# Building the score operands of heads 0 and 1 in place, and normalising the expert slots after attention

## The chip, the cores and the metric

The kernel runs on the 8 cores of one Trainium2 chip. Each core takes one batch entry of 512 tokens with 256 features and does the whole layer for it; nothing is exchanged between cores. The time is that of the device for one execution, in microseconds, on the slowest core. Three runs of the kernel before gave 269.8 us in the median (269.24 to 271.11).

## The reference

```
scaling = 1/sqrt(16); 16 heads; Q, K, V = x @ W.T, each head 32 wide
Q1, Q2 = split(Q); K1, K2 = split(K)                # two branches of 16 features per head
A1 = where(causal, Q1 @ K1.T * scaling, -inf)       # A2 the same with Q2, K2
attn = softmax(A1) - lam * softmax(A2)              # lam: one number per head
O = attn @ V;  O = O / sqrt(mean(O*O) + eps) * rms_scale * 0.2
x = layernorm(x + concat(O) @ Wo.T)
# soft mixture of 8 experts, 128 slots each
xn = rmsnorm(x, norm_gamma);  sn = rmsnorm(slot_embeds, slot_norm_gamma)
logits = xn @ sn.T                                   # tokens x experts x slots
dispatch = softmax over tokens; combine = softmax over all slots
slots = dispatch.T @ xn;  h = gelu(slots @ w1 + b1);  eo = h @ w2 + b2
x = layernorm(x + combine @ eo)
```

## The kernel before

Sixteen heads stand in four groups of four (`HG`, `GH`). Each head's scores are made for both branches and for four query tiles of 128 rows against the 128 to 512 keys that the causal mask leaves. That work is cut in five units per head (`S_UNITS`), written S(h,u) below. For each unit TensorE makes the scores (L533) and adds the mask (L543), VectorE reduces the row extreme (L989, L993), and ScalarE takes the exponential with its row sum (L770). Four PSUM banks hold units, so TensorE can be at most four units ahead of ScalarE. One head later the two branches are combined by VectorE (L1014) and GpSimd (L870, L874), TensorE transposes the result (L556), ScalarE or VectorE copies it out (L778, L999), and from head 6 on TensorE multiplies it with V (L576).

The scores need more than single-pass precision. Each of Q and K is split in a rounded high part and a low rest, and a "stack" holds the parts of one branch below each other, so that one pass over 64 rows sums high times high, high times low and low times high. Q's stack is block diagonal over the two branches (`q_stack`, 128 x 2 x 4 x 512), K's is `k_stack` (128 x 4 x 512). TensorE projects a whole group at once: two weight matrices of 128 columns (b = 0 for Q, b = 1 for K), each in four matmuls of 256 columns, the steps Q0, Q1, Q2, QK (L506). ScalarE writes the high part into `stage` (step QH, L753) and VectorE the low rest (QL, L949 and L952). The parts then have to change partitions, and that is done through DRAM: SyncE's queue writes both parts of `stage` to `qk_scr` (L458, 256 KB each) and, when both matrices of the group are written, reads them back in 8 DMAs into `q_stack` and `k_stack` (`load_stack`, L448, together 1.5 MB). A group's first score unit waits for all 8.

The order of all of this is one list, `ORDER`, made by `attention_order`; each engine walks through the list and issues its own part of every step. An engine that waits at one step does nothing of the later ones. The list begins with the projections of groups 0 and 1 (with `SS`, the squares of the expert slots on VectorE, L963, and their norms on GpSimd, L861), then V of the four key tiles (V on TensorE, L514; VE on ScalarE, L759), then `NS` (the slots divided by their norm, VectorE, L973) and `SN`, `SE` (their transposes, L522, and the copies to `sn_t`, L759). Then the score loop: three units of scores ahead, then E(h,u), S three units later, and what is placed at slot (h,u). Groups 2 and 3 are projected in the loop, during heads 1 to 5. `NH` and `NL` split the transposed slots in high and low parts on GpSimd during heads 8 to 15 (L891, L893).

SyncE's queue follows the list too: the writes and reads of group 0, those of group 1, then 4.9 MB of weights and constants that are needed later (L468 to L471), then those of groups 2 and 3. Transfers on this queue are served in the order of issue. Attention ends in a written-out list: the last heads' transposes, the output product (L611), the layer norm (L1059 to L1072), and the expert part, whose first step makes logits with the slots' high and low parts (L639 to L644, the list `MIX`).

Of the kernel before, what the change touches and what calls it, by code (L numbers as in the profile page):

```python
# [30 lines left out]
P = 128  # L31
# [45 lines left out]

def attention_order():
# [52 lines left out]
    for n, (_, h, u) in enumerate(scores):  # L131
# [10 lines left out]
        ("SQ", 0, 0), ("PV", q, 1), ("PV", q, 3), ("PV", q, 2), ("WR", 3, 0), ("WO", 0, 0), ("OC", q, 0), ("OS", q, 0),  # L142
        ("RW", p, 0), ("MS", q, 0), ("RT", p, 0), ("MR", q, 0), ("WO", 0, 1), ("RX", p, 0), ("RW", q, 0), ("RT", q, 0),
        ("WO", 1, 0), ("WO", 1, 1), ("RX", q, 0), ("WO", p, 0), ("WO", p, 1), ("WO", q, 0), ("WO", q, 1)]
# [3 lines left out]
MISC = [x for x in ORDER if x[0] in ("QK", "V", "SN", "MS", "RT")]  # L148
# [16 lines left out]
def layer(nc, t, out):  # L165
    ctx = ExitStack()
    with ctx:
# [20 lines left out]
        sn_t = keep("sn_t", [P, DC, E * S])  # L188
# [9 lines left out]
        powers = keep("powers", [P, 2, 16])  # L198
        inv_sum2 = keep("inv_sum2", [P, H, NT])
# [52 lines left out]
        slot_raw, a = place("slot_raw", [P, E, D], top[0] - 4 * PAIRS * (2 * (P_SLOTS - 1) + AT_SLOTS - 3))  # L252
        slot_n, a = place("slot_n", [P, E, D], a)
        slot_gamma, a = place("slot_gamma", [P, D], a)
        lam_in, a = place("lam_in", [P, 2, 2, H, DH], a)
# [4 lines left out]

        at = stack_at
# [7 lines left out]
        sn_lo, _ = place("sn_lo", [P, DC, E * S], sn_at, F32R)  # L269
# [940 lines left out]
```

## Time and profile before

| | us |
|---|---|
| median of three runs | 269.8 |
| the profiled execution, whole | 269.3 |
| its span, first to last instruction, slowest core | 267.5 |
| spans of the eight cores | 263.4 to 267.5 |
| TensorE busy | 217.8 (81%) |
| VectorE busy | 204.8 (77%) |
| ScalarE busy | 161.5 (60%) |
| GpSimd busy | 94.2 (35%) |

The profiled execution lies 0.5 us under the median, and 1.8 us of it lie outside the span. No engine is busy all the time, so shares alone name no bound: the kernel goes through stages, and each is read from what ends its waits. L-numbers are lines of the kernel before. PE is TensorE, PEld its weight load, DVE VectorE, ACT ScalarE, POOL GpSimd, SPq the issues of SyncE's queue. An fp32 matmul or weight load stands in the trace as two records.

### The profile page before, as it was taken

To read this page: it belongs to the slowest core of one execution; us is meant where nothing else is said; L and a number is where in the kernel's file an instruction comes from. 1 tells how busy PE (TensorE), PEld (TensorE's weight loads), DVE (VectorE), ACT (ScalarE), POOL (GpSimd) and SP (SyncE) were. 2 spreads that over 40 slices of the span, in tenths; PEclk is the share of its full clock that TensorE was granted. 3 is DMA by queue.
4 is the path that set the end of the run, shared out by engine and by line. 5 is a ranking of instruction groups with operands and counts; after the bars stand their busy time and mean duration, and the time that the engine had idled before them with its cause. 6 is when DMAs were issued, how large, how long until landed. Compare 5 with 4: busy or idle time off the path is not lost.

```text
span 267.5 us, 4086 instructions; the slowest of 8 cores (263.4 to 267.5 us)
## 1 busy us (share of the span) xinstructions
PE 217.8 (81%) x1400; PEld 168.3 (63%) x1400; DVE 204.8 (77%) x401; ACT 161.5 (60%) x455; POOL 94.2 (35%) x113
## 2 busy tenths in 40 slices
PE   0596847988779779697967886999899799999991
PEld 0482434655446546365645664777899799899990
DVE  2061647887897999899994347685799999999965
ACT  1011547678889998779974104783956399795200
POOL 5009101222434576946667018000000019185004
PEclk9999785899968999959997997999999999999996
DMA  6958959995960930000069920000019688000002
GB/s 93 370 160 209 134 165 196 276 390 214 177 184 11 180 59 1 1 2 0 1 221 300 322 104 0 0 1 0 2 50 330 250 315 310 6 2 0 2 0 78
DMA packets 10964, 34.24 MB, mean 128 GB/s; under 512 B 1600, under 2 KB 2624, under 8 KB 8640
## 3 DMA queue, kind: packets, MB, share of 16 engines
q1 hardware_dynamic: 10080, 31.17, 41.0%
q10 hardware_dynamic: 864, 2.82, 3.1%
q8 instruction: 11, 0.18, 0.3%
q14 instruction: 9, 0.07, 0.1%
HBM read 29.26 MB, written 4.72 MB: 127 GB/s over the span
## 4 chain that ended last, share of the span: by engine, by line
DVE 39%; PE 27%; DMA 15%; ACT 11%; issue 3%; POOL 3%; SPq 0%; POOLq 0%; DVEq 0%; ACTq 0%
DMA qk_scr<-stage 8%; DVE prob L1014 6%; DVE neg_max L993 6%; ACT prob L770 6%; DVE w_lo L1119 5%; DMA w_qk<-in_w_qk 3%; DMA k_stack<-qk_scr 3%; DVE h_hi L1111 3%; DVE max_run L1123 3%; DVE h_lo L1112 2%; PE psum L576 2%; POOL inv_rms L902 2%; PE psum L506 2%; PE psum L533 2%; PE psum L556 2%
## 5 line engine op out<-in xcount | busy, mean ns | idle before, releaser
L770 ACT ACTIVATE prob<-psum,neg_max 128x512 f32<-128x512 f32 (+3 forms) x128 | 66.9, 547 | 18.0 <-DVE neg_max L993 17.0
L533 PE MATMUL psum<-k_stack,q_stack 128*128 128x512 f32 (+3 forms) x128 | 43.8, 415 | 18.0 <-ACT prob L770 14.5
L993 DVE TENSOR_REDUCE neg_max<-psum 128x1 f32<-128x384 f32 (+1 forms) x96 | 43.9, 498 | 6.6 <-PE psum L543 5.7
L533 PEld LDWEIGHTS psum<-k_stack,q_stack 128*128 128x128 f32 x128 | 23.6, 216 | 34.2 <-ACT prob L770 29.8
L870 POOL TENSOR_TENSOR prob<-prob,weight 128x128 f32<-128x128 f32 (+1 forms) x32 | 15.9, 517 | 59.2 <-DVE weight L1008 59.2
L556 PE MATMUL psum<-ident,prob 128*128 128x128 f32 x160 | 28.6, 301 | 3.2 <-DVE prob L1014 2.3
L686 PE MATMUL psum<-slots_t,w 128*128 128x128 f32 x256 | 30.0, 275 | 0.9 <-ACT slots_t L814 0.9
L686 PEld LDWEIGHTS psum<-slots_t,w 128*128 128x128 f32 x256 | 29.3, 192 | 1.2 <-issue 1.2
L1014 DVE SCALAR_TENSOR_TENSOR prob<-prob,weight 128x512 f32<-128x512 f32 (+1 forms) x32 | 28.9, 942 | 0.0
L770 ACT ACTIVATION_READ_ACCUMULATOR prob<-psum,neg_max 128x1 f32 x128 | 28.9, 226 | 0.0
L506 PE MATMUL psum<-x_t,w_qk 128*128 128x256 f32 x64 | 20.1, 441 | 10.0 <-DMA w_qk<-in_w_qk 10.0
L778 ACT ACTIVATE attn_t<-psum 128x512 f32<-128x512 f32 (+1 forms) x42 | 22.7, 543 | 4.3 <-PE psum L556 4.2
L556 PEld LDWEIGHTS psum<-ident,prob 128*128 128x128 f32 x160 | 20.6, 156 | 4.8 <-ACT attn_t L778 2.4
L543 PE MATMUL psum<-mask_b,ident_b 128*128 128x256 bf16 (+1 forms) x80 | 22.9, 286 | 0.0
L842 ACT ACTIVATE w_hi<-w 128x1024 fp32r<-128x1024 f32 x16 | 16.1, 1057 | 9.6 <-PE psum L699 7.4
L1119 DVE TENSOR_TENSOR w_lo<-w,w_hi 128x1024 fp32r<-128x1024 f32 x16 | 21.4, 1381 | 0.2 <-ACT w_hi L842 0.2
L824 ACT ACTIVATE h_sb<-psum,b_sb 128x128 f32<-128x128 f32 x64 | 17.9, 373 | 5.5 <-PE psum L686 5.5
L506 PEld LDWEIGHTS psum<-x_t,w_qk 128*128 128x128 f32 x64 | 13.0, 226 | 11.3 <-DMA w_qk<-in_w_qk 10.0
L697 PE MATMUL psum<-w_hi,h_hi 128*128 128x256 f32 x64 | 18.7, 293 | 0.7 <-DVE h_lo L1112 0.6
L698 PE MATMUL psum<-w_lo,h_hi 128*128 128x256 f32 x64 | 18.1, 283 | 0.0
L699 PE MATMUL psum<-w_hi,h_lo 128*128 128x256 f32 x64 | 18.1, 283 | 0.0
L874 POOL TENSOR_TENSOR prob<-prob 128x384 f32<-128x384 f32 x16 | 16.3, 1021 | 1.3
(140 smaller groups left out, 460.9 us busy)
## 6 DMA issues: line engine op xcount, KB each, us to landing
w<-in_w SPq DMA_DIRECT2D x16, 1024.0 KB, 8.7
qk_scr<-stage SPq DMA_DIRECT2D x16, 256.0 KB
q_stack<-qk_scr SPq DMA_DIRECT2D x8, 256.0 KB, 5.5
k_stack<-qk_scr SPq DMA_DIRECT2D x8, 256.0 KB, 6.4
slot_raw<-in_slot ACTq DMA_DIRECT2D x1, 1024.0 KB, 12.4
q_stack<-qk_scr SPq DMA_DIRECT2D x8, 128.0 KB, 4.9
k_stack<-qk_scr SPq DMA_DIRECT2D x8, 128.0 KB, 7.1
b_sb<-in_b SPq DMA_DIRECT2D x1, 1024.0 KB, 10.6
```

Of the source, the lines that this page charges most:

```text
L506: last = mm(misc_bank(n)[:, cols], w_qk[:, a, b, c, :], x_t[:, c, cols], start=c == 0, stop=c == DC - 1)
L533: mm(s_bank(n)[:, col:col + KEYS[qt]], q_stack[hg % 2][:, branch, a % GH, P * qt:P * qt + P], k_stack[hg % 2][:, a % GH, 0:KEYS[qt]], star ...
L543: mm(out, ident_b[:], mask_b[:, 0:blocks, :], start=False, stop=True, skip_group_check=True)\
L556: last = nc.tensor.transpose(t_bank(n)[:, col + P * (qt - j):col + P * (qt - j) + P], prob[a % P_SLOTS][:, 0, P_COL[qt] + P * j:P_COL[qt] ...
L686: last = mm(h_bank(n)[:, S * q:S * q + S], w1_sb[k][:, c, P * hc:P * hc + P], slots_t[:, c, S * e:S * e + S], start=c == 0, stop=c == DC - 1)
L697: mm(eo_bank(e), hi, w2_hi[e % 2][:, hc, :], start=hc == 0, stop=False)
L698: mm(eo_bank(e), hi, w2_lo[k][:, hc, :], start=False, stop=False)
L770: last = ac(prob[a % P_SLOTS][:, branch, P_COL[qt]:P_COL[qt] + KEYS[qt]], s_bank(n)[:, col:col + KEYS[qt]], ACT.Exp, scale=-1.0, bias=neg_ ...
L778: ac(attn_t[a % AT_SLOTS][:, T_AT[b]:T_AT[b] + T_SIZE[b]], t_bank(n)[:, 0:T_SIZE[b]], ACT.Copy).then_inc(trans_free[n % 2], 1)
L993: last = v.tensor_reduce(neg_max[:, a, branch, qt:qt + 1], s_bank(n)[:, col:col + KEYS[qt]], AX.X, ALU.min)
L1014: last = v.scalar_tensor_tensor(p1, p2, weight2[:, a, qt:qt + 1], p1, ALU.mult, ALU.add)
L1119: v.tensor_tensor(w2_lo[e % W_SLOTS][:, 4 * k:4 * k + 4, :], w2, w2_hi[e % 2][:, 4 * k:4 * k + 4, :].bitcast(F32), ALU.subtract).then_inc( ...
```

## The change

Heads 0 and 1 (`DIRECT` = 2) no longer take the trip through DRAM. A second weight tensor `w_dir` holds, for each of these heads and for Q and K, the head's columns of both branches repeated four times (`COPIES`), so that one projection puts four copies of every feature where the stack wants its parts (step DP). ScalarE rounds the copies that shall be high parts into `dir_part`, with a scale per row that is zero on the others (DH); VectorE subtracts that from the projection and writes the stack (DL): rows with scale zero get the high part or the rest as their place asks. Group 0's trip carries heads 2 and 3 alone. Group 0's own projections follow behind the direct ones, its K matrix behind the first four score units. Group 1's projections move from ahead of the loop to heads 1 and 2, group 2's to heads 2 and 3, group 3's to heads 5 and 6, V to heads 4 and 5.

The slots: `SS` and `NS` move to the written-out list after head 15. ScalarE divides the slots by their norms (8 copies with a scale), the first half is transposed behind the output product and the second behind the second logits step of `MIX`, and ScalarE and VectorE split high and low straight from PSUM, with the gamma as a scale per row. GpSimd's NH and NL are gone, and so are the slots' 1 MB and the gamma's 128 KB from the head of the kernel; the slots are fetched after head 11's scores. The weights of expert 3 are fetched when the slots' transposes are done, since they lie over them.

```diff
+DIRECT, COPIES = 2, 4
-    first, second = ([(kind, hg, b) for b in range(2) for kind in ("Q0", "Q1", "Q2", "QK", "QH", "QL")] for hg in range(2))
-    order = first + [("SS", 0, 0)] + second + [(kind, j, 0) for j in range(NT) for kind in ("V", "VE")]
-    order += [("NS", 0, 0)] + [(kind, n // 2, n % 2) for n in range(SN_PIECES) for kind in ("SN", "SE")]
+    order = [("MB", 0, 0), ("DP", 0, 1), ("DH", 0, 1), ("DP", 0, 0), ("DH", 0, 0), ("DL", 0, 1), ("DL", 0, 0)]
+    order += [(kind, 0, 0) for kind in ("Q0", "Q1", "Q2", "QK", "QH", "QL")]
...
+    for kind, u in (("Q0", 0), ("Q1", 0), ("Q2", 0), ("QK", 0), ("QH", 0), ("QL", 1)):
+        at(0, u, kind, 0, 1)
+    for b in (1, 0):
+        at(0, 1, "DP", 1, b)
+        at(0, 1, "DH", 1, b)
+        at(0, 3 - b, "DL", 1, b)
+    for hg in range(1, HG):
         for b in range(2):
-            for kind, u in (("Q0", 1), ("Q1", 2), ("Q2", 3), ("QK", 4), ("QH", 5), ("QL", 6)):
-                at(2 * hg - 3 + b, u, kind, hg, b)
+            for kind, u in (("Q0", 0), ("Q1", 1), ("Q2", 2), ("QK", 3), ("QH", 4), ("QL", 5)):
+                h = (1, 2, 5)[hg - 1] + b
+                at(h + u // NU, u % NU, kind, hg, b)
+    for j in range(NT):
+        at(4, j, "V", j, 0)
+        at(4, j + 1, "VE", j, 0)
...
 SyncE's queue
+                sp.dma_start(w_dir[:, 0], t["w_dir"][:, 0]).then_inc(dir_in[0], 16)
+                sp.dma_start(row_scale[:], t["row_scale"]).then_inc(rows_in, 16)
+                sp.dma_start(mask[:], t["mask"]).then_inc(mask_in, 16)
                 sp.dma_start(w_qk[:, 0], t["w_qk"][:, 0]).then_inc(first_in, 16)
+                sp.dma_start(w_dir[:, 1], t["w_dir"][:, 1]).then_inc(dir_in[1], 16)
                 sp.dma_start(w_qk[:, 1:], t["w_qk"][:, 1:]).then_inc(qk_in, 16)
-                sp.dma_start(mask[:], t["mask"]).then_inc(mask_in, 16)
+                    heads = slice(DIRECT, GH) if hg == 0 else slice(0, GH)
+                        skip = 2 * DIRECT if a == 0 else 0
...
+                sp.wait_ge(scores_ready, s_seq(GH * (HG - 1) - 1, NU - 1) + 1)
+                sp.dma_start(slot_n[:], t["slot"]).then_inc(slot_in, 16)
...
 TensorE
+                    elif kind == "DP":
+                        for c in range(DC):
+                            last = mm(misc_bank(n), w_dir[:, a, b, c, :], x_t[:, c, :], start=c == 0, stop=c == DC - 1)
+                        if a < DIRECT and b == 0:
+                            for part in range(2):
+                                pe.wait_ge(*misc_read(misc("DP", a, part)))
+                        elif a % GH == (DIRECT if hg == 0 else 0) and b == 0:
                             pe.wait_ge(stack_in[hg % 2], 16 * N_LOADS * (hg // 2 + 1))
...
 ScalarE
+                        ac(dir_part[:, b, :], misc_bank(m), ACT.Copy, scale=row_scale[:, b:b + 1]).then_inc(dir_ready, 1)
+                            last = ac(slot_n[:, e], slot_n[:, e], ACT.Copy, scale=slot_sq[:, 2, e:e + 1])
...
 VectorE
+                            last = v.tensor_tensor(k_stack[0][:, a, :], misc_bank(m), dir_part[:, b, :].bitcast(F32), ALU.subtract)
+                            for k in range(2):
+                                rows = slice(64 * k, 64 * k + 64)
+                                last = v.scalar_tensor_tensor(q_stack[0][rows, k, a, :], misc_bank(m)[rows], -SCALE,
+                                                              dir_part[rows, b, :].bitcast(F32), ALU.mult, ALU.subtract)
...
+                def slot_low(c, half_e):
+                    dve.wait_ge(sn_high, DC * half_e + c + 1)
+                    v.scalar_tensor_tensor(sn_lo[:, c, part], sn_bank(c), slot_gamma[:, c:c + 1],
+                                           sn_hi[:, c, part].bitcast(F32), ALU.mult, ALU.subtract).then_inc(sn_split, 1)
```

## Rows read from the trace of the kernel before

**Rows 1.** The page's part 4: the chain that ended last, by engine.
```profile
DVE 39%; PE 27%; DMA 15%; ACT 11%; issue 3%; POOL 3%; SPq 0%; POOLq 0%; DVEq 0%; ACTq 0%
```
**Rows 2.** The chain in order of time, first 37 us: start us, us, what.
```profile
0.74 9.21 DMA w_qk<-in_w_qk
10.00 5.81 PE psum L506 x16
...
17.24 9.05 DMA qk_scr<-stage
...
27.59 8.93 DMA k_stack<-qk_scr
```
**Rows 3.** Timeline (start, us, engine, line), 13 to 37 us, projections.
```profile
13.82 0.60 ACT L753 ACTIVATE stage<-psum 128x512 fp32r<-128x512 f32 x1 [7.19 <-PE psum L506]
14.45 0.69 DVE L949 SCALAR_TENSOR_TENSOR stage<-psum,stage 128x512 fp32r<-128x512 f32 x1 [11.45 <-ACT stage L753]
15.83 0.60 ACT L753 ACTIVATE stage<-psum 128x512 fp32r<-128x512 f32 x1 [1.42 <-PE psum L506]
...
19.09 5.31 PE L514 MATMUL psum<-w_v,x_t 128*128 128x512 f32 x12
```
**Rows 4.** Timeline of ScalarE: the first exponentials of heads 0 to 4, 6, 7, 8.
```profile
37.90 0.69 ACT L770 ACTIVATE prob<-psum,neg_max 128x512 f32<-128x512 f32 x1 [3.54 <-DVE neg_max L993]
...
44.23 0.69 ACT L770 ACTIVATE prob<-psum,neg_max 128x512 f32<-128x512 f32 x1 [1.04 <-DVE neg_max L993]
...
49.49 0.69 ACT L770 ACTIVATE prob<-psum,neg_max 128x512 f32<-128x512 f32 x1 [1.09 <-DVE neg_max L993]
...
56.72 0.69 ACT L770 ACTIVATE prob<-psum,neg_max 128x512 f32<-128x512 f32 x1 [0.39 <-DVE neg_max L993]
...
63.64 0.69 ACT L770 ACTIVATE prob<-psum,neg_max 128x512 f32<-128x512 f32 x1
...
78.13 0.69 ACT L770 ACTIVATE prob<-psum,neg_max 128x512 f32<-128x512 f32 x1 [0.39 <-DVE neg_max L993]
...
83.99 0.69 ACT L770 ACTIVATE prob<-psum,neg_max 128x512 f32<-128x512 f32 x1
...
89.62 0.69 ACT L770 ACTIVATE prob<-psum,neg_max 128x512 f32<-128x512 f32 x1 [0.20 <-DVE neg_max L993]
```
**Rows 5.** SyncE's queue: the reads of group 1's stacks.
```profile
38.81 1.73 SPq L448 DMA_DIRECT2D q_stack<-qk_scr  x4
41.56 1.72 SPq L448 DMA_DIRECT2D k_stack<-qk_scr  x4
```
**Rows 6.** Windows: us, busy of PE, PEld, DVE, ACT, POOL, PEclk, DMA share, GB/s.
```profile
40.00:45.00 5.00, 3.18 (x10) 1.86 (x9) 3.45 (x10) 3.08 (x14) 0.00 (x0) 0.50 1.00 196
...
87.00:96.00 9.00, 7.37 (x56) 4.72 (x55) 8.99 (x20) 8.41 (x31) 5.80 (x8) 1.00 0.90 174
```
**Rows 7.** Timelines: VectorE's combination alone, and beside GpSimd's split of the slots.
```profile
82.03 1.27 DVE L1014 SCALAR_TENSOR_TENSOR prob<-prob,weight 128x512 f32<-128x512 f32 x2
...
98.09 1.77 DVE L1014 SCALAR_TENSOR_TENSOR prob<-prob,weight 128x512 f32<-128x512 f32 x2
...
98.38 1.07 POOL L891 CAST sn_hi<-sn_t 128x512 fp32r<-128x512 f32 x1
```
**Rows 8.** Groups of the first 40 us: slot squares and slot transposes, busy and mean.
```profile
L963 DVE CUSTOM_DVE_ANT_0 slot_n<-slot_raw 128x256 f32<-128x256 f32 x8 | 2.8, 421 | 0.0
...
L522 PE MATMUL psum<-ident,slot_n 128*128 128x128 f32 x16 | 1.9, 275 | 0.3 <-DVE slot_n L973 0.3
```
**Rows 9.** Timelines past attention: where VectorE, ScalarE wait, and the output product.
```profile
148.84 0.69 DVE L1018 COPY o_sb<-psum 128x512 f32<-128x512 f32 x1 [2.95 <-PE psum L576]
...
153.82 5.35 PE L611 MATMUL psum<-w_o,on 128*128 128x256 f32 x24
...
159.58 0.51 ACT L796 ACTIVATE xn<-xn,small 128x256 f32<-128x256 f32 x1 [7.70 <-POOL small L907]
...
160.24 0.41 PE L623 MATMUL psum<-ident,xn 128*128 128x128 f32 x2 [1.07 <-ACT xn L796]
```

More of the change, by code:

```diff
@@ L250, in layer @@
         assert a <= base + 4 * (DC * N + HG * 2 * DC * P + DC * HD)
[L252 to L255, printed above, removed]
+        dir_part, a = place("dir_part", [P, 2, N], top[0] - 4 * PAIRS * (2 + AT_SLOTS - 3), F32R)
+        w_dir, a = place("w_dir", [P, DIRECT, 2, DC, P], a)
+        lam_in, a = place("lam_in", [P, 2, 2, H, DH], top[0] - 4 * PAIRS)
         lam_dot, a = place("lam_dot", [P, 2, H], a)
         assert a <= top[0], (a, top[0])
+        slots_at = stack_at + 2 * 4 * 2 * GH * N
+        slot_n, _ = place("slot_n", [P, E, D], slots_at)
         at = stack_at
@@ L386, in layer @@
         sl_bank = lambda b: psum[:, 6 + b, :]
+        sn_bank = lambda c: psum[:, 6 + c, :]
         h_bank = lambda n: psum[:, n % 2, :]
@@ L446, in load_stack @@
                             rows = slice(64 * m + DH * k, 64 * m + DH * (k + parts.stop - parts.start))
-                            stack = (q_stack[hg % 2][rows, m], k_stack[hg % 2][rows])[b]
-                            sp.dma_start(stack.bitcast(F32), view[m, DH * parts.start:DH * parts.stop])\
+                            stack = (q_stack[hg % 2][rows, m, heads], k_stack[hg % 2][rows, heads])[b]
+                            sp.dma_start(stack.bitcast(F32), view[m, DH * parts.start:DH * parts.stop, heads])\
                                 .then_inc(stack_in[hg % 2], 16)
@@ L490, in _, with slot_transposes @@
                 mm = nc.tensor.matmul
+                def slot_transposes(c, half_e):
+                    for e in range(4):
+                        last = nc.tensor.transpose(sn_bank(c)[:, P * e:P * e + P],
+                                                   slot_n[:, 4 * half_e + e, P * c:P * c + P], ident[:])
+                    last.then_inc(sn_ready, 1)
                 for kind, a, b in ORDER:
@@ L879, in _ @@
                             g.tensor_tensor(eps_sum[:, hg], eps_sum[:, hg], sums, ALU.mult).then_inc(eps_ready, 1)
[L880 to L893 removed]
+                    elif kind == "SS":
+                        pool.wait_ge(slot_squares, 1)
+                        g.tensor_tensor(slot_sq[:, 1], slot_sq[:, 0], half[:, 0:E], ALU.pow).then_inc(slot_norms, 1)
                     elif kind == "MR":
@@ L970, in _ @@
                                               ALU.max, ALU.mult))
-                        chain(v.reciprocal(slot_sq[:, 2], slot_sq[:, 1]))
-                        for e in range(E):
-                            last = v.scalar_tensor_tensor(slot_n[:, e], slot_raw[:, e], slot_sq[:, 2, e:e + 1],
-                                                          slot_gamma[:], ALU.mult, ALU.mult)
-                        last.then_inc(slots_normed, 1)
+                        v.reciprocal(slot_sq[:, 2], slot_sq[:, 1]).then_inc(slots_inv, 1)
                     elif kind == "LD":
@@ L1181, in layouts @@
         "rms_col": np.tile(rms_scale, GH)[:, None], "gamma": over_rows(norm_gamma),
-        "slot_gamma": over_rows(slot_norm_gamma), "slot": slot_embeds.transpose(1, 0, 2),
+        "slot_gamma": slot_norm_gamma.reshape(DC, P).T,
+        "w_dir": qk[:, 0].reshape(P, 2, DC, GH, 2, 1, DH)[:, :, :, :DIRECT].repeat(COPIES, axis=5)
+        .transpose(0, 3, 1, 2, 4, 5, 6).reshape(P, DIRECT, 2, DC, P),
+        "row_scale": np.where([(rows // DH % COPIES) // 2 == 1, rows // DH % 2 == 1], [[-SCALE], [1.0]], 0.0)
+        .T.astype(np.float32), "slot": slot_embeds.transpose(1, 0, 2),
         "w1": w1.reshape(E, DC, P, HID).transpose(0, 2, 1, 3), "w2": w2.reshape(E, HC, P, D).transpose(0, 2, 1, 3),
```

134 lines of the change are left out of this document (80 added, 54 removed).

## The prediction

> **What bounds the kernel now.** I read the chain of waits by engine first: VectorE has 39% of it, TensorE 27%, transfers 15% [rows 1]. Transfers are no engine's busy time, so 15% of the span is time in which the cores mostly stand. The chain in order of time says where: weights until 10.00 us, projections of group 0 until 15.8, then 9.05 us for the writes to DRAM and 8.93 us for the reads back [rows 2]. The first exponential starts at 37.90 us after 3.54 us of idle time on ScalarE [rows 4]. What is removed must come from these 37 us; what is moved goes into the score loop. There I read the first exponential of each head: heads with a projection set in them start 7.2 and 6.9 us apart (49.49 to 56.72 to 63.64), head 7 without one takes 5.6 (83.99 to 89.62) [rows 4]. So the loop has little free time where the change wants to put more work, and a set costs about 1.3 us of a head's period.
>
> **Step 1, the first scores.** The direct K projection waits for x and 256 KB of weights at the head of the queue, as the first projection did, so it starts at 10.0 again [rows 2]. It streams 2 x 512 columns in fp32 as a set does in 4 x 256. A set took 3.8 us (10.00 to 13.82) and the next 2.0 (to 15.83) [rows 2, 3]. So K is projected at 13.8 and Q at 15.8; ScalarE's copy (0.60) ends at 16.4. VectorE writes the Q stack in two instructions of 64 rows. No row shows such a form; from below, half of the 128-row form, 0.35 each; from above, the full 0.69 [rows 3]; I take 0.65, as an instruction's columns, not its rows, are the same. The stack stands at 17.7. TensorE's set for heads 2 and 3 lies beside it. First scores at 17.8; VectorE does QL (0.69) first, then the first reduction at 19.1; the first exponential comes at 19.8 instead of 37.90 [rows 4]: **-18.1 us**. The mask and identity, waited for ahead of VectorE's stream, now stand third and second in their queues and are hidden by the 13.8 us.
>
> **Step 2, head 0 gets longer.** Before, head 1 began 6.3 us after head 0 [rows 4]. Now K of heads 2 and 3 is projected from 19.5 to 21.4, then one unit of scores, the direct K of head 1 to 23.7 and Q to 25.4. ScalarE has the copies of these ahead of E(0,2), so that unit starts at 26.1; its three last units need 1.0 each, lambda and its VectorE steps 0.7, the first reduction of head 1 0.7. Head 1 begins at 30.7, 10.9 after head 0: **+4.6**. Lead left: 13.5.
>
> **Step 3, heads 2 and 3 through DRAM.** Their last part is staged near 22.8. The trip before took 18 us from there (9.05 + 8.93) [rows 2] with twice the bytes and other loads around it: the upper end. From below: 0.75 MB of reads at the 174 GB/s that the last group's reads show [rows 6], 4.5 us, with about 3 us for the write ahead. I take 9, so 32; the scores of head 2 are wanted by 34.6 (head 2 at 30.7 + 5.3 = 36.0, less a reduction). Nothing is lost, and 6 us would be at the upper end.
>
> **Step 4, one more set.** Group 1 now goes through heads 1 and 2, and group 2 begins beside it: one set above what heads 2 and 3 had: **+1.3** [rows 4]. Head 3 begins at 43.8, and head 4 would begin at 51.4.
>
> **Step 5, the new wait.** Group 1's last part is staged at 44.0, just behind head 3's first reduction. SyncE then issues the write, and the reads from 44.7. A group reads 1.5 MB: between 87 and 96 us the queue moved 9.0 us x 174 GB/s = 1.57 MB with the DMA engines 0.90 busy, which is one whole group [rows 6]; group 1's own reads were issued from 38.81 on, the K part only at 41.56, when its write had landed [rows 5]. I take 9.3 us: the stacks are full at 54.0. TensorE stands at S(4,0) from about 46.5, and behind it in its stream stand head 2's transposes, group 2's last set and all of V; ScalarE can finish head 3, VectorE too. After 54.0 come S(4,0), half a set, S(4,1), a transpose, half a set, then ScalarE's high copy and E(4,0): 3.0 us, so 57.0 instead of 51.4: **+5.6**. Between the ends: no wait if the reads took 4 us; +7 if K's write holds the reads back by 1.5. The trip was hidden before behind V, the slots and heads 0 to 3.
>
> **Step 6, V in the loop.** V cost nothing ahead of the loop; three of its four tiles took 5.31 us at 2.4 GHz, so four take 7.1 [rows 3], and the four copies on ScalarE hide beside them. All stand between S(4,3) and S(5,2). With TensorE's scores and transposes there, about 6 us, the stream needs 13.1 us from 54.0 to S(5,2); ScalarE then reaches head 6 at 72.5, 15.5 us after head 4, where 14.5 stood before (63.64 to 78.13) [rows 4]: +1.0, because TensorE's lead of three units covers the rest. That is at full clock. Between 40 and 45 us TensorE was granted 0.50, that is 1.2 GHz, after it had stood for most of the reads [rows 6]; it stands again from 46.5 to 54. From below no low stretch, from above the whole stretch of 13 us low, of which half is lost. Work as dense as V's speaks for the lower end: I take 4 us low, +2 on top: **+3.0**.
>
> **Step 7, group 3 later.** Its two sets now lie in heads 5 to 7, whose periods were free of them [rows 4]: 2 x 1.3 = **+2.6**. Group 2's writes queue behind the 4.9 MB of later weights, as before; they and its reads end near 80, and head 8 wants them at 86: nothing.
>
> **Step 8, the slots leave GpSimd.** VectorE's combination takes 1.27 us alone and 1.77 with GpSimd's rounding of the slots beside it [rows 7]. Four such overlaps are 2.0; half of them on the path: **-0.9**. The Trainium skill, "SBUF — State Buffer", on the shared port pair, says that a VectorE instruction with two operands from SBUF and a GpSimd one block each other for the whole instruction; by that rule four of 1.07 would give back up to 4.3, and the row shows half a microsecond each.
>
> **Step 9, the slots past attention.** The squares on VectorE are 2.8 us [rows 8] in an idle time of 2.95 [rows 9]: nothing left over. The 8 scaled copies on ScalarE, 0.51 each from the nearest form, 4 us, lie in 7.70 us of idle time; 8 transposes of 1.0 us (half of 16 in 1.9) fit into TensorE's 1.07 [rows 8, 9]. The two high copies stand ahead of `xn`: +0.2. The second half stands in the logits steps, where TensorE has hardly a gap: 1.0 for its 8 transposes: together **+1.2**. If the covers fail, VectorE's squares and two low parts come to +2.
>
> **Sum** against the profiled execution: 269.3 - 18.1 + 4.6 + 1.3 + 5.6 + 3.0 + 2.6 - 0.9 + 1.2 = 268.6. The median of the runs is 0.5 above that execution, so **269.1 us**.
>
> **Rivals.** *The second trip is short* (0.28). For it: nothing else is in the queue when group 1 reads, while group 1's reads before had the end of its own writes beside them [rows 5]. Against it: the last group, equally alone, shows the 9 us. If 1.5 MB took 5.6, the wait of step 5 shrinks by 3.7: 265.4. The Trainium skill, "DMA: Bandwidth & Descriptors", gives a fit of about 2 us and bytes over 436 GB/s for one transfer; by that page 1.5 MB would be here in 5.6 us.
>
> *TensorE stays slow through V* (0.24), the slower side. The place is S(4,0) to S(5,2); the price is half of some 12.6 us at the low clock, 6.3 where I have 2: +4.3, 273.4. It decides if the granted clock is still 0.50 when V of the second tile starts. For it: before, the clock stayed at 0.50 over all of 40 to 45 with TensorE at work for 3.18 of 5.00 us [rows 6]. Against: V is dense work. The Trainium skill, "TensorE: Matmul & The Clock Gate", Part 1, says that an idle engine falls to half rate and activity lifts it; the rows agree on the fall.
>
> *The first scores are no earlier by 18* (0.03): mask, identity or row scales late, or w_qk behind w_dir; 6 us lost, about 275.
>
> My forecast has 0.42, other mishaps 0.03. A measurement here tells about 1% from no change, 2.7 us: faster means under 267.1, slower over 272.5. Faster: 0.28 and 0.04 of the forecast's spread, 0.32. Slower: 0.24 and 0.03 less 0.01 that falls inside, 0.26. Same: 0.42. The range runs from beyond the first rival to beyond the second, 264.3 to 273.8; the forecast's own is 266.5 to 271.5.
>
> **What would show it.** First exponential near 19.8; head 1 10 to 11 us later; a wait of SyncE's reads ahead of S(4,0), with TensorE idle for 6 us or more; head 4 at 57; V between 57 and 68 with the clock beside it; head 8 near 88 to 89; VectorE's combination at 1.3 in heads 8 to 11; logits one us longer. If head 4 begins before 53 or V is done before S(4,0), my steps 5 and 6 are wrong.

## The result

The changed kernel takes 274.73 us in the median of four runs (273.72 to 275.87), the kernel before on the same chip 269.52 (269.03 to 271.11). The ratio is 1.0166, with a 95% interval of 1.0119 to 1.0213: the change makes the kernel 1.7% slower. The forecast was 269.1 us, and its range ended at 273.8. (The medians of the kernels below are over all their executions; the ratios leave out those in which one die ran at a lower clock, and experiments 9 and 11 have no ratio for that reason.)

The page of the changed kernel, first its head, then part 4, the chain by engine, then a group of part 5 (busy us, mean ns, idle us before it with what ended most of it):

```profile
span 272.9 us, 4129 instructions; the slowest of 8 cores (267.9 to 272.9 us)
...
PE 220.2 (81%) x1416; PEld 169.1 (62%) x1416; DVE 205.1 (75%) x403; ACT 167.5 (61%) x467; POOL 84.2 (31%) x105
...
DVE 33%; PE 32%; ACT 18%; DMA 8%; issue 4%; POOL 3%; SPq 0%; POOLq 0%; DVEq 0%; ACTq 0%
...
L573 PE MATMUL psum<-k_stack,q_stack 128*128 128x512 f32 (+3 forms) x128 | 44.7, 426 | 27.6 <-DMA k_stack<-qk_scr 15.9
```

Transfers had 15% of the chain [rows 1] and now have 8%, so what was to be removed was removed. But one wait for `k_stack` stands in the last line with 15.9 us. The chain in order of time, up to that wait (start us, us, what):

```profile
0.74 6.46 DMA w_dir<-in_w_dir
7.24 6.53 PE psum L549 x8
13.79 0.69 ACT dir_part L810
14.51 0.68 DVE q_stack L1023
...
41.02 0.70 DVE stage L1003
...
41.80 5.61 DMA qk_scr<-stage
...
48.75 10.81 DMA k_stack<-qk_scr
59.61 0.80 PE psum L573
```

The two transfers of the start, 9.05 and 8.93 us [rows 2], are gone from the first 37 us and have come back between 41.8 and 59.6 with 5.61 and 10.81: group 1's trip. It was hidden before. The first exponentials show what that does (ScalarE's timeline, heads 0 to 6; rows 4 hold rows of the same kind before):

```profile
17.72 0.69 ACT L832 ACTIVATE prob<-psum,neg_max 128x512 f32<-128x512 f32 x1 [1.60 <-DVE neg_max L1055]
...
28.46 0.69 ACT L832 ACTIVATE prob<-psum,neg_max 128x512 f32<-128x512 f32 x1 [1.05 <-DVE neg_max L1055]
...
34.48 0.68 ACT L832 ACTIVATE prob<-psum,neg_max 128x512 f32<-128x512 f32 x1
...
41.30 0.75 ACT L832 ACTIVATE prob<-psum,neg_max 128x512 f32<-128x512 f32 x1
...
63.93 0.68 ACT L832 ACTIVATE prob<-psum,neg_max 128x512 f32<-128x512 f32 x1
...
74.01 0.68 ACT L832 ACTIVATE prob<-psum,neg_max 128x512 f32<-128x512 f32 x1
...
79.24 0.76 ACT L832 ACTIVATE prob<-psum,neg_max 128x512 f32<-128x512 f32 x1
```

Core 3 is the slowest core after, core 0 was before [rows 4]. On core 3 itself heads 0, 3, 4, 6, 8 and 12 began at 34.6, 53.4, 60.3, 76.3, 87.2 and 113.0 before and begin at 17.7, 41.3, 63.9, 79.2, 92.6 and 119.2 now. That gives a ledger of one core: start −16.9; head 0 +4.3; heads 1 and 2 +0.5; **head 3 +15.7**; heads 4 and 5 −0.7; heads 6 and 7 +2.5; heads 8 to 11 +0.7; head 15 to the first logits −1.3; logits to the expert matmuls +0.6; together +5.4, of 5.6 between that core's spans. At head 3 the lead was still 12.1 us. One head later it was a deficit of 3.7, and it stayed one.

Two entries of this ledger flatter the change. Before, core 3 had a granted TensorE clock of 0.79 over heads 4 and 5 and of 0.86 from head 15 to the logits, and needed 16.0 and 33.9 us there; core 1 at 0.96 and 1.00 needed 14.7 and 30.3. By the medians of the eight cores heads 4 and 5 cost 1.2 us instead of gaining 0.7, and the way from head 15 to the expert matmuls, 54.3 before and 57.0 after, costs 2.7 instead of gaining 0.7. Head 3 stays the largest entry by far, with +14.7.

The waits of the stretch from 40 to 80 us (engine, tile and line, what was waited for: us in total, times, longest) show who stood still, and SyncE's queue shows why:

```profile
PE psum L573 <- DMA k_stack<-qk_scr: 15.9, 1, 15.9
...
ACT attn_t L840 <- PE psum L596: 14.1, 1, 14.1
```

```profile
34.61 7.76 SPq L481 DMA_DIRECT2D qk_scr<-stage  x4
42.47 2.87 SPq L470 DMA_DIRECT2D q_stack<-qk_scr  x4
47.42 1.76 SPq L470 DMA_DIRECT2D k_stack<-qk_scr  x4
49.23 0.42 SPq L491 DMA_DIRECT2D w_o<-in_w_o  x1
```

K's last part is staged at 41.7, its write to DRAM has landed at 47.4, when the reads of K's stack are issued, and S(4,0) starts at 59.61: 17.9 us for the trip, 12.2 of them from the first K read (15.6 to 17.9 on the eight cores, 16.8 in the median). ScalarE waits not for scores but at a copy of head 2's transposes, which stand behind S(4,0) on TensorE. Windows (us, busy of PE, PEld, DVE, ACT, POOL, PEclk, DMA share, GB/s) through the wait:

```profile
44.00:47.00 3.00, 0.00 (x0) 0.00 (x0) 3.00 (x7) 3.00 (x12) 1.96 (x3) 1.00 0.94 232
47.00:50.00 3.00, 0.00 (x0) 0.00 (x0) 0.87 (x2) 1.39 (x5) 0.00 (x0) 0.51 1.02 147
50.00:53.00 3.00, 0.00 (x0) 0.00 (x0) 0.00 (x0) 0.00 (x0) 0.00 (x0) 0.50 1.05 150
53.00:56.00 3.00, 0.00 (x0) 0.00 (x0) 0.00 (x0) 0.00 (x0) 0.00 (x0) 0.50 1.11 128
56.00:59.00 3.00, 0.00 (x0) 0.00 (x0) 0.00 (x0) 0.00 (x0) 0.00 (x0) 0.50 1.00 130
59.00:62.00 3.00, 2.39 (x7) 1.48 (x8) 0.69 (x1) 0.00 (x0) 0.00 (x0) 0.50 1.05 377
62.00:65.00 3.00, 3.00 (x16) 2.62 (x15) 0.79 (x2) 1.65 (x4) 0.00 (x0) 0.64 1.03 427
65.00:68.00 3.00, 3.00 (x13) 1.71 (x12) 3.00 (x9) 2.10 (x7) 1.40 (x3) 1.00 1.01 415
```

For nine us no engine works at all, and the 16 DMA engines are busy throughout at 128 to 150 GB/s. From 59 on, when the weights flow, the same busy share moves 377 to 427.

### The profile page after: what moved, and what is told of

Read it like the earlier page. It is cut to its first block, busy times and chain, and to the rows that moved or that the text cites. A ratio compares the mean times of both kernels' runs of the same rounds, so it can differ in the third digit from the quotient of the medians.

```text
span 272.9 us, 4129 instructions; the slowest of 8 cores (267.9 to 272.9 us)
## 1 busy us (share of the span) xinstructions
PE 220.2 (81%) x1416; PEld 169.1 (62%) x1416; DVE 205.1 (75%) x403; ACT 167.5 (61%) x467; POOL 84.2 (31%) x105
## 4 chain that ended last, share of the span: by engine, by line
DVE 33%; PE 32%; ACT 18%; DMA 8%; issue 4%; POOL 3%; SPq 0%; POOLq 0%; DVEq 0%; ACTq 0%
ACT prob L832 11%; DVE w_lo L1191 5%; DMA k_stack<-qk_scr 4%; PE psum L573 3%; DVE prob L1076 3%; DVE h_hi L1183 3%; DVE max_run L1195 3%; PE psum L596 3%; PE psum L555 3%; ACT attn_t L840 2%; DVE neg_max L1055 2%; DVE h_lo L1184 2%; PE psum L616 2%; PE psum L549 2%; DMA w_dir<-in_w_dir 2%
## 5 line engine op out<-in xcount | busy, mean ns | idle before, releaser
L832 ACT ACTIVATE prob<-psum,neg_max 128x512 f32<-128x512 f32 (+3 forms) x128 | 67.4, 556 | 14.6 <-DVE neg_max L1055 12.2
L573 PE MATMUL psum<-k_stack,q_stack 128*128 128x512 f32 (+3 forms) x128 | 44.7, 426 | 27.6 <-DMA k_stack<-qk_scr 15.9
L1055 DVE TENSOR_REDUCE neg_max<-psum 128x1 f32<-128x384 f32 (+1 forms) x96 | 44.6, 500 | 16.6 <-PE psum L583 15.6
L573 PEld LDWEIGHTS psum<-k_stack,q_stack 128*128 128x128 f32 x128 | 23.8, 214 | 42.4 <-ACT prob L832 17.5
L932 POOL TENSOR_TENSOR prob<-prob,weight 128x128 f32<-128x128 f32 (+1 forms) x32 | 15.9, 517 | 88.5 <-DVE weight L1070 88.5
L840 ACT ACTIVATE attn_t<-psum 128x512 f32<-128x512 f32 (+1 forms) x42 | 22.7, 543 | 18.2 <-PE psum L596 17.9
L832 ACT ACTIVATION_READ_ACCUMULATOR prob<-psum,neg_max 128x1 f32 x128 | 30.0, 235 | 0.0
L1076 DVE SCALAR_TENSOR_TENSOR prob<-prob,weight 128x512 f32<-128x512 f32 (+1 forms) x32 | 26.8, 877 | 0.0
L541 PE MATMUL psum<-x_t,w_qk 128*128 128x256 f32 x64 | 20.7, 434 | 0.7 <-DVE stage L1000 0.4
L888 ACT ACTIVATE h_sb<-psum,b_sb 128x128 f32<-128x128 f32 x64 | 17.9, 373 | 5.5 <-PE psum L731 5.5
L549 PE MATMUL psum<-x_t,w_dir 128*128 128x512 f32 x16 | 10.1, 791 | 7.2 <-DMA w_dir<-in_w_dir 7.2
```

Source lines behind the costliest of these rows:

```text
L541: last = mm(misc_bank(n)[:, cols], w_qk[:, a, b, c, :], x_t[:, c, cols], start=c == 0, stop=c == DC - 1)
L573: mm(s_bank(n)[:, col:col + KEYS[qt]], q_stack[hg % 2][:, branch, a % GH, P * qt:P * qt + P], k_stack[hg % 2][:, a % GH, 0:KEYS[qt]], star ...
L832: last = ac(prob[a % P_SLOTS][:, branch, P_COL[qt]:P_COL[qt] + KEYS[qt]], s_bank(n)[:, col:col + KEYS[qt]], ACT.Exp, scale=-1.0, bias=neg_ ...
L840: ac(attn_t[a % AT_SLOTS][:, T_AT[b]:T_AT[b] + T_SIZE[b]], t_bank(n)[:, 0:T_SIZE[b]], ACT.Copy).then_inc(trans_free[n % 2], 1)
L1055: last = v.tensor_reduce(neg_max[:, a, branch, qt:qt + 1], s_bank(n)[:, col:col + KEYS[qt]], AX.X, ALU.min)
L1076: last = v.scalar_tensor_tensor(p1, p2, weight2[:, a, qt:qt + 1], p1, ALU.mult, ALU.add)
```

## The experiments

Theory: the loss is the wait at S(4,0), and its length is that of group 1's whole trip, write and reads, which now starts too late. The rivals, from run to run: the wait only covers another bound (V, the sets in the loop, TensorE's low clock), the slots' move is the loss, or the trip is long for a reason from outside (the weights behind it, the order of the reads, the other seven cores). Each expectation says what the two readings of that run give. The changed kernel's ratio, 1.0166, stands to compare with. Heads' starts are first exponentials; core 3 unless another is named.

**1. Without group 1's reads.** The eight reads of group 1 are left out, and TensorE does not wait for them; heads 4 to 7 score zeros.

```diff
-                    if b == 1:
+                    if b == 1 and a != 1:
                         for k in range(2):
                             load_stack(a, k)
...
 TensorE, ahead of S(4,0)
+                            if hg == 1:
+                                for k in range(2):
+                                    pe.wait_ge(stacks_zero[k], 2)
```

> Group 1's eight reads (heads 4 to 7) are left out, so those heads score zeros; everything else stays. It prices the wait ahead of S(4,0) as a whole. On the slowest core of the changed kernel TensorE stood 15.9 us there and head 4 began 22.6 us after head 3. Theory A (the wait is what lost the gain): head 4 begins about 7 us after head 3 instead of 22.6, the kernel takes 274.7 - 15 + 1 to 3 (V and the sets in the loop find less slack) = 261 to 263. Rival B (the loop is full, V and the moved sets take the time anyway): the wait only hides them; 268 or more.

Measured: 259.07 us, ratio 0.9597 (0.9538 to 0.9657), 15.6 us under the changed kernel by the medians. Heads 3 and 4 on its slowest core:

```profile
41.35 0.75 ACT L836 ACTIVATE prob<-psum,neg_max 128x512 f32<-128x512 f32 x1
...
49.03 0.75 ACT L836 ACTIVATE prob<-psum,neg_max 128x512 f32<-128x512 f32 x1
```

Head 3 lasts 7.7 us instead of 22.6, and nothing takes the place of the wait: heads 4 and 5 take 15.2 (15.3 in the changed kernel), heads 6 and 7 13.3 (13.4). The wait costs its full length, and the rest of the change, with free stacks, would be worth 4%.

**2. Q's reads early.** Group 1's Q stack is read as soon as Q is written, not behind K's write.

```diff
+                    if (a, b) == (1, 0):
+                        load_stack(1, 0)
                     if b == 1:
                         for k in range(2):
-                            load_stack(a, k)
+                            if (a, k) != (1, 0):
+                                load_stack(a, k)
```

> Only the place of group 1's four Q reads in SyncE's order changes: they are issued as soon as Q's write has landed, ahead of K's writes, instead of behind them. Theory A (the trip is long because both matrices are read back only after K is staged, and K's reads wait for a write that shares the engines with Q's reads): K's write lands 2.5 to 3.5 us after its issue instead of 5.6, only 0.75 MB is left to read, the stacks are full 10 to 11 us after K is staged instead of 17.8; head 4 begins 6 to 8 us earlier, kernel about 268. Rival B (K's reads themselves are slow, 12 us, from what runs beside them): head 4 begins 2 to 3 us earlier, kernel about 272.

Measured: 270.99 us, 1.0037 (0.9994 to 1.0081), 3.7 us gained by the medians. Here are its reads of K, and the wait that is left (36 to 64 us):

```profile
46.33 1.72 SPq L470 DMA_DIRECT2D k_stack<-qk_scr  x4
```

```profile
PE psum L576 <- DMA k_stack<-qk_scr: 13.0, 1, 13.0
```

The K reads need 7.7 us (46.33 to S(4,0) at 54.00) instead of 12.2, so Q's reads were part of those 12.2. The write landed no sooner: K was staged at 39.0, 7.3 us ahead of the reads. It now stands behind the early Q reads. The trip is 15.0 us (median of the cores 14.3 against 16.8). So Q's reads beside K's are one piece of the wait, but two legs, one behind the other, stay.

**3. The weights later.** The 4.9 MB of later weights wait until S(4,0) is done.

```diff
                     if (a, b) == (1, 1):
+                        sp.wait_ge(scores_ready, s_seq(GH, 0) + 1)
```

> The 4.9 MB of later weights are issued only when head 4's first scores are made, so that nothing follows group 1's K reads on the queue. Theory A (the reads' own rate): K's reads take 11 to 12 us from their first issue as before, head 4 begins within 1 us of where it did; the kernel is the same or 1 to 2 us slower, as group 2's writes come later. Rival B (the weights, which all cores read from the same addresses, slow K's reads: packets of 2 KB took 160 to 350 ns beside them against 84): K's reads take 6 to 8 us, head 4 begins 4 to 5 us earlier, 270 to 271.

Measured: 273.34 us, 1.0109 (1.0048 to 1.0170). The trip takes 15.9 us instead of 17.9, K's reads 10.0. With nothing but stack reads in the queue the windows show this:

```profile
47.00:50.00 3.00, 0.00 (x0) 0.00 (x0) 0.40 (x1) 0.93 (x5) 0.00 (x0) 0.50 0.97 168
50.00:53.00 3.00, 0.00 (x0) 0.00 (x0) 0.00 (x0) 0.00 (x0) 0.00 (x0) 0.50 1.01 158
53.00:57.00 4.00, 0.00 (x0) 0.00 (x0) 0.00 (x0) 0.00 (x0) 0.00 (x0) 0.50 0.29 45
```

On core 3 the weights behind the reads cost them some 2 us; by the medians of the eight cores it is 0.7 (10.1 against 10.8), and the interval of the ratio overlaps that of the changed kernel, so a gain of the whole kernel is not shown. The rest is the reads' own: DMA engines full at 158 to 168 GB/s, and then a thin tail.

**4. V inside the wait.** V goes to head 3, ahead of S(4,0), where TensorE stands, and K's set of group 2 goes two units back.

```diff
-        at(4, j, "V", j, 0)
-        at(4, j + 1, "VE", j, 0)
+        at(3, (0, 0, 1, 1)[j], "V", j, 0)
+        at(3, (1, 1, 2, 2)[j], "VE", j, 0)
+                u += 2 * ((hg, b) == (2, 1))
```

> V's four projections are moved from head 4 to just ahead of S(4,0), into the time in which TensorE stands; group 2's K projection starts two units later. Theory A (V costs TensorE's time in heads 4 and 5): head 4 begins as before, heads 4 and 5 together take 12.5 to 13 instead of 15.3 us, kernel 272. Rival B (those heads are held by something else, ScalarE or the low clock): 15 us as before, kernel 274 to 275.

Measured: 271.26 us, 1.0046 (1.0010 to 1.0083), 3.5 us gained by the medians. TensorE's wait shrank from 15.9 to 10.0, since V fills part of it, but the trip takes 18.0 on the slowest core (16.2 to 18.0 on the eight) and head 4 can't begin sooner.

Heads 4 and 5 take 14.0 to 15.1 us, against 14.9 to 15.9. That looks like rival B, but this run cannot tell, for the granted clock over these heads was 0.81 to 0.89 where it had been 0.96 to 1.00. Where it stayed at 1.00, these heads take 14.9 to 15.2 us with V in them (experiment 1, eight cores) and 12.5 to 13.6 with V ahead of S(4,0) (experiments 11 and 13, three cores). So V costs about 2 us there, and in experiment 4 the low clock took most of that back. By the medians of the cores 0.6 us of the gain lie in head 3, 0.7 in heads 4 and 5, and 1.3 in heads 8 to 11, where the clock differs too (step 8 below); the rest is spread.

**5. The slots' part alone.** Projections, loads and trips as in the kernel before; only the slots are normalised past attention.

```diff
+    order = first + [("MB", 0, 0)] + second + [(kind, j, 0) for j in range(NT) for kind in ("V", "VE")]
-    order += [("NS", 0, 0)] + [(kind, n // 2, n % 2) for n in range(SN_PIECES) for kind in ("SN", "SE")]
-        at(H // 2 + 2 * n, 3, "NH", n, 0)
-        at(H // 2 + 2 * n + 1, 3, "NL", n, 0)
```

> The slots' part of the change alone: projections, stacks, V and the trip through DRAM as before, all of group 0 and 1 ahead of the loop; the slots are fetched, normalised and transposed past attention as in the change. Theory A (the second half of the slots' transposes costs time in the logits steps): the head is 0 to 2 us shorter for want of 1.1 MB of loads and of the slots' work; from the first logits to the expert part 1 to 2 us longer; kernel 269 to 271. Rival B (the slots' part is free or gains, the whole loss is that of the stacks' part): 267 to 268.

Measured: 269.87 us, 0.9973 (0.9916 to 1.0030). Heads 8 to 11 take 24.5 us (25.8 before on this core), the way from the first logits to the expert matmuls 26.0 (24.3): about 1.4 gained and 1.7 lost. In the whole kernel the slots' part is worth nothing that can be measured, and the loss belongs to the stacks.

**6. Group 1 projected earlier.** Q of group 1 is projected from head 0's fourth unit on, K from head 1 on.

```diff
-                at(h + u // NU, u % NU, kind, hg, b)
+            first = NU * h if hg > 1 else (NU, 3)[b == 0]
+                at((first + u) // NU, (first + u) % NU, kind, hg, b)
```

> The change with group 1's projections earlier: Q's from head 0's fourth unit on and K's in head 1 instead of heads 1 and 2. Theory A (the trip lasts 16 to 18 us from K's staging whatever the place, so what counts is when it starts): K is staged about 6 us earlier, the stacks are full 6 us earlier, TensorE stands 9 to 10 us instead of 16; kernel 268 to 269. Rival B (earlier sets stretch heads 0 and 1 by as much): K staged at most 3 us earlier, kernel 272.

Measured: 269.81 us, 0.9949 (0.9868 to 1.0030). K is staged at 35.1 instead of 41.7, and S(4,0) starts at 53.0: the trip again takes 17.9 us, and the wait falls from 15.9 to 10.0. The trip moved as a whole by 6.6 us, and the wait shrank by 5.9.

**7. The three edits of 2, 4 and 6 together.**

> The change with three edits together: group 1's projections earlier, its Q reads as soon as Q's write has landed, V ahead of S(4,0). Theory A, from the sizes of each alone (6, 3.7 and 3.4 us, the last smaller where there is less of a wait to fill): 261 to 264, faster than the kernel before. Rival B (they share one wait, and V's 7 us of TensorE now lie in the path, since little of the wait is left): 266 or more.

Measured: 267.39 us, 0.9872 (0.9776 to 0.9969). The wait left is 4.6 us; K is staged at 36.9, its reads are issued only at 47.55, and S(4,0) starts at 55.2. The gains do not add up, because the edits of 2 and 6 work against each other. K's receipt comes 10.6 us after staging, and 4.2 of these pass before the write is even issued: SyncE first waits for the receipt of Q's write (38.7) and issues Q's reads, and only then K's write. The chain has the rest:

```profile
41.10 6.43 DMA qk_scr<-stage
```

The trip is 18.3. The higher of the two forecasts was the better one.

**8. Half of K's reads.** For group 1 the K stack is read for two of its four heads only.

```diff
                     heads = slice(DIRECT, GH) if hg == 0 else slice(0, GH)
+                    if (hg, b) == (1, 1):
+                        heads = slice(0, 2)
```

> Group 1's four K reads fetch two of the four heads (heads 6 and 7 score with zeros), 0.375 MB instead of 0.75 MB. Theory A (K's reads are held by their rate): 12.2 us from the first issue to full stacks become 7 to 8, head 4 begins 4 to 5 us earlier. Rival B (held by latency, and by what is in flight beside them): 11 to 12 us as before.

Measured, from the trace alone: the reads are issued at 45.16, and S(4,0) starts at 52.51, 7.35 us later instead of 12.2; on core 5 it is 6.2 against 10.7. The wait:

```profile
PE psum L575 <- DMA k_stack<-qk_scr: 11.6, 1, 11.6
```

Half the bytes of K take 40% off, and still more than half of the time is left: the reads are bound mostly by how much they move, with Q's reads in flight beside them as before.

**9. The reads in another order.** Per stack part both branches, instead of per branch all parts.

```diff
-                    for m in range(2):
-                        for k, parts in STACK_PARTS[b]:
+                    for k, parts in STACK_PARTS[b]:
+                        for m in range(2):
```

> The change with one edit: the four reads of a matrix are issued in the order rows 0+, 64+, 16+, 80+ instead of 0+, 16+, 64+, 80+, so that two in flight write to rows far apart. Same bytes. Theory A (K's reads are slow because reads in flight fill the same few rows of SBUF): K's 12.2 us from first issue fall to 8 to 9, kernel 270 to 272. Rival B (they are slow on the DRAM side, where all cores read back at once): no change, 274 to 275.

Measured: 278.42 us, the kernel before beside it 274.32, without a ratio, so the kernel's time decides nothing here. The trip is 18.5 us on core 0 and 17.7 on core 5; over the eight cores it is 14.1 to 19.1, 17.1 in the median, against 15.6 to 17.9 and 16.8. The order of the reads gains nothing.

**10. Edits 2, 4, 6 and 9 together.**

> The three edits together (group 1 earlier, its Q reads early, V ahead of S(4,0)) and the reads in the other order. Theory A (order matters): 1 to 3 us under the three alone, ratio to the kernel before 0.977 to 0.983. Rival B: the same as the three, 0.987.

Measured: 269.61 us, 0.9840 (0.9742 to 0.9938), the same as experiment 7 within the intervals. The wait at S(4,0) was 2.3 to 5.1 us on the eight cores (4.6 on the slowest core of experiment 7).

**11. Group 1 from head 0 on.** As 10, with K of group 1 from head 0's fourth unit on and Q already from its second.

```diff
-            first = NU * h if hg > 1 else (NU, 3)[b == 0]
+            first = NU * h if hg > 1 else (3, 1)[b == 0]
```

> As the four edits, but group 1's Q set begins at head 0's second unit and K's at its fourth, so K is staged another 2 to 3 us earlier. Theory A (TensorE still stood 4 to 5 us at S(4,0) with three edits, so the start of the trip still counts): the wait falls to 2 us or less, ratio 0.975 to 0.982. Rival B (the early sets push heads 0 and 1 back by as much): 0.985 to 0.990.

Measured: 271.43 us against 274.32, lowest 263.91, without a ratio. TensorE stands at S(4,0) for 0 to 0.3 us on six of the cores, 0.7 and 1.3 on the others: the trip is hidden. Heads 1 and 2 take 14.8 to 16.4 us instead of 11.8 to 13.0; the sets put there are what the cover costs.

**12. The changed kernel on one core.** Core 0 alone does its work, and the output of the others is a copy of its.

> The changed kernel as it is, on core 0 alone; its output is given for all eight batch entries. Only the trip is read from it: from K's staging of group 1 to full stacks it took 17.9 us on the slowest of eight cores (5.7 us until K's write had landed, 12.2 us for K's reads). Theory A (the eight cores' reads and writes of their scratch in DRAM get in each other's way): the trip falls to 9 to 12 us on one core, K's reads to 5 to 6. Rival B (the core's own engines are the limit: how a transfer is spread over them and over SBUF): 16 to 18 us as on eight cores.

Measured: 272.9 us (one run). Its reads and its wait (38 to 62 us):

```profile
41.07 2.71 SPq L470 DMA_DIRECT2D q_stack<-qk_scr  x4
46.30 1.72 SPq L470 DMA_DIRECT2D k_stack<-qk_scr  x4
```

```profile
PE psum L573 <- DMA k_stack<-qk_scr: 15.3, 1, 15.3
```

K staged at 40.3, reads issued at 46.3, S(4,0) at 57.65: a trip of 17.3 us with seven cores idle, against 17.8 on the same core with all at work. That is one execution, but the forecast for contention was 9 to 12 us, and it is ruled out as the cause of the length.

**13. Experiment 11 without the edit of 9.**

> The change with three edits: group 1's projections in heads 0 and 1 (Q from the second unit, K from the fourth), its Q reads as soon as Q's write has landed, V ahead of S(4,0); the reads in the change's own order. Theory A (the trip's start was the fault of the change; with it hidden the change's early scores count): TensorE stands under 1 us at S(4,0), ratio to the kernel before 0.970 to 0.980. Rival B (moving the sets forward only moves the loss into heads 1 to 3): 0.985 or more.

Measured: 263.97 us against 270.61, ratio **0.9746 (0.9712 to 0.9781)**: 2.5% faster than the kernel before and the fastest complete version. Its head of the page, and its chain from 26 to 70 us:

```profile
span 262.0 us, 4129 instructions; the slowest of 8 cores (256.4 to 262.0 us)
```

```profile
32.32 4.67 DMA qk_scr<-stage
...
39.41 6.10 DMA qk_scr<-stage
...
46.91 6.80 DMA k_stack<-qk_scr
53.76 0.50 PE psum L578
```

K is staged at 35.4, and the trip takes 18.4 us, no less than in the kernels above. The chain still runs through it, but TensorE waits only 1.4 us at S(4,0) (0 to 1.3 on the other cores), because the trip starts 6 us earlier, 9 on core 3, and V lies beside it. Against the changed kernel on core 3, heads 0 and 1 begin 1 us earlier, head 4 at 52.7 instead of 63.9.

## Why the prediction was wrong

**Step 1, the first scores: right, a little better.** The weights had landed at 7.24, where 10.0 was taken from the first projection before [rows 2]; the forecast of 19.8 became 17.7. VectorE's 64-row instructions took 0.70 each, the upper of the two bounds:

```profile
14.51 1.39 DVE L1023 SCALAR_TENSOR_TENSOR q_stack<-psum,dir_part 64x512 fp32r<-64x512 f32 x2 [0.70 <-ACT dir_part L810]
```

**Steps 2 and 4: right.** Head 0 lasts 10.7 us (10.9 forecast), and head 3 begins at 41.3 (43.8), earlier by what step 1 gave. Step 4's +1.3 is there too: +0.5 in heads 1 and 2, and head 3 takes 7.7 us instead of 6.9 where nothing waits (experiment 1). **Step 3: right;** no wait for group 0's stacks stands in the chain.

**Step 5, the new wait: right in place, its term mis-sized.** TensorE stands at S(4,0) for the reads, with head 2's transposes and V behind it, as the step says. Its size is the error: +5.6 forecast, and 14.9 measured, head 3's 22.6 us less the 7.7 it takes in experiment 1. By the kernels' medians the wait is worth 15.6. The step took 10.0 us from staging to full stacks (44.0 to 54.0): 9.3 for the reads, 0.7 for all that comes before. The trip takes 17.9 there, and 15.0 to 18.5 on the cores read in nine other runs (2, 3, 4, 6, 7, 9, 10, 12, 13). Two things were missing.

One is the write. Group 1's K reads cannot be issued until K's write has its receipt, and that came 5.7 us after staging. The step had this leg only in its upper end, with 1.5. The nearest row for the reads, the last group's 9 us [rows 6], holds eight reads issued back to back, at 86.64 and 88.46, long after both writes had landed. It shows the rate of reads and says nothing of a trip. Even for the reads 9.3 was short: the last of these eight landed at 97.3, 10.7 us after the first was issued. Here Q's reads start at 42.47, run on beside K's write and then beside K's reads: from the first Q read to S(4,0) it is 17.1 us.

The other is a row that was on hand. The trip of group 0 runs from the issue of its last write at 17.24 to the end of the last read at 36.52 [rows 2]: 19.3 us for the same kinds of transfers with the same dependence between them. (Step 3 counted it as 18, the two legs of 9.05 and 8.93 without the 1.3 us in which the K reads were issued.) Step 3 used it as an upper end for half the bytes; step 5, with all the bytes, didn't use it. With 19.3 from 44.0 the stacks would have been full at 63.3, S(4,0) and head 4 9.3 us later than forecast, and the sum 277.9 instead of 268.6, against 274.9 of the profiled execution; with 18 it is 276.6.

The Trainium skill, "DMA: Bandwidth & Descriptors", "Anatomy of one DMA", has a fit of 2 us and bytes over 436 GB/s for one transfer issued by GpSimd; the 5.6 us for 1.5 MB that the first rival took from it is an estimate by that page, for eight transfers from SyncE's queue. These runs disagree with it for transfers of this form: 0.75 MB of K took 7.7 us in experiment 2, and the full DMA engines moved 158 to 168 GB/s in experiment 3. The weights that followed moved at up to 427 GB/s, near the page's rate.

**Step 6, V in the loop: too dear by 2.** Heads 4 and 5 take 15.3 us where the step's working has 17.5. About 2 us of that are V's (experiment 4). The low clock it priced came: TensorE works at 0.50 from 59.6 to 62 and is at 1.00 from 65 on. But V's first tile starts only at 64.76, after the low stretch:

```profile
64.76 1.88 PE L555 MATMUL psum<-w_v,x_t 128*128 128x512 f32 x4
```

The +2 for a low clock is what the step has too much: at 1.00 throughout, in experiment 1, these heads take 14.9 to 15.2, hardly less.

**Step 7: right.** Heads 6 and 7 take 13.4 us, +1.9 on core 0's 11.5 before and +2.5 on core 3's 10.9, where +2.6 stood.

**Step 8: right in kind, undone by the clock.** VectorE spends 5.5 us on the combinations of heads 8 to 11 on core 3, 7.7 before: 2.2 less, near the 2.0 that the step took from its rows. One of them, beside the row of 1.77 before:

```profile
98.05 1.27 DVE L1076 SCALAR_TENSOR_TENSOR prob<-prob,weight 128x512 f32<-128x512 f32 x2
```

But heads 8 to 11 as a whole took 26.6 us on core 3, 0.7 more than before. The trace shows where it went. Head 8 alone on core 3 and on core 0 (columns as in the windows above):

```profile
92.64:100.01 7.37, 6.92 (x37) 5.13 (x38) 5.20 (x13) 5.05 (x19) 2.43 (x5) 0.62 0.94 150
90.90:96.39 5.49, 4.73 (x37) 3.41 (x38) 5.20 (x13) 4.94 (x20) 2.75 (x5) 1.00 1.08 158
```

The same instructions take 1.9 us longer at a granted clock of 0.62. On the two cores that stayed at 1.00 through heads 8 to 11 (0 and 6) these heads take 24.3 us, 1.5 and 1.3 less than before, as with the slots' part alone (24.4 to 24.5 on all cores); the six others fell to 0.58 to 0.62 in head 8 and to 0.74 to 0.78 in head 10 and take 26.6. Ahead of the fall TensorE was busy for 1.28 and 1.42 of 2.00 us (88 to 92 on core 3), but core 0 had such stretches too and did not fall. The prediction priced low clock in step 6 and not here.

**Step 9: too cheap.** The squares lie in VectorE's idle time, the scaled copies took 3.3 us in ScalarE's, the second half's transposes 1.03 on TensorE:

```profile
157.74 3.30 ACT L818 ACTIVATE slot_n<-slot_n,slot_sq 128x256 f32<-128x256 f32 x8 [1.68 <-DVE slot_sq L1037]
```

```profile
171.51 1.03 PE L523 MATMUL psum<-ident,slot_n 128*128 128x128 f32 x8
```

But from the first logits to the expert matmuls it is 24.9 to 26.9 us on the eight cores, against 23.9 to 24.4 before, and with the stretch ahead of it, from head 15 on, the median core pays +2.7 (57.0 against 54.3), where +1.2 stood. Experiment 5, with the slots' part alone, pays about as much (56.7), so it belongs to this part; how much of it is low clock (0.89 to 0.94 in at least one of the two legs on every core after, 0.93 in the second before) was not separated. Core 3, slow here before, hides it: −0.7 in its ledger.

**The rivals.** "The second trip is short" (0.28) has the opposite sign of what happened. It and the forecast erred in the same step, and no case had more than 1.5 us above the 10 of the trip. "TensorE stays slow through V" (0.24) came nearest in time with 273.4, but for a reason that the windows refute: V ran at full clock. The outcome was a case that had no chance of its own, and therefore the range ended 1 us short of it. The sign that the prediction named, TensorE idle for 6 us or more ahead of S(4,0), appeared with 15.9.

In the sum, against core 3's ledger: the start gained 1.2 less than forecast (core 3 had been 3.3 us ahead of core 0 there before), head 0 cost 0.3 less, **step 5 cost 9.3 more**, heads 4 and 5 3.7 less, steps 7 and 9 together 2.0 less, heads 8 to 11 1.6 more. That comes to 6.1 of the 6.3 us between 268.6 and 274.9. The errors beside step 5 nearly cancel, in part by luck: in heads 4 and 5 and after head 15 the changed kernel is compared with a core that ran at a low clock before.

What stays open: which part of the 6 us of K's write is data and which is the wait for its receipt; why reads of the stacks move 128 to 168 GB/s where the weights move up to 427; and what decides whether a core's clock falls in head 8.

## What to carry to other kernels

A trip through DRAM is a write, its receipt and the reads in series: price it by a whole trip of the same kernel, from the staged part to the first user, never by the rate of reads that had their data waiting. When a change brings work forward, the trip that was hidden behind the old, slow start becomes the next wait, so ask for each transfer how many us of cover it had and how many are left; here it needed 18 and had about 2. The cure was not a shorter trip but an earlier one: the edits that shortened it gained 1.4 (within the noise) and 3.7 us, and starting its projections in head 0, with V as cover and Q read back early, turned +1.7% into −2.5%. And when an edit moves a read ahead on a queue, look at what the issuing engine then can't issue while it waits for that read's turn: here K's write lost 4 us (experiment 7).

## What the runs showed of the hardware

- Reads of the stacks keep the 16 DMA engines full at 128 to 168 GB/s while they are the main traffic, and the weights behind them move 377 to 427 GB/s at the same busy share. With a busy share near 1.0, the GB/s beside it decides whether a queue is really moving data.
- The same trip takes 17.3 us on core 0 with seven idle cores and 17.8 there with all eight at work.
- From the issue of K's last write to its receipt it takes 5.6 to 6.1 us on the eight cores of the changed kernel, 6.4 to 7.1 with Q's reads ahead of it on the queue (experiment 2), 6.2 to 6.6 in experiment 7.
- TensorE stood from 43.7 to 59.6 us on core 3. Its granted clock was 1.00 from 44 to 47, 0.51 from 47 to 50, 0.50 until 62, 0.64 from 62 to 65, then 1.00.
- Head 8 takes 5.5 us on a core whose clock stays at 1.00 and 7.4 on one at 0.58 to 0.62, in the same execution of the same program.
